# Routed experts of rank 8 and up: four lists of 32 tokens in TensorE's columns instead of one list of 64

**Trace summary.** One profiled execution on the slowest core, in us unless ns is written; L12 is line 12 of the kernel. 1 busy time (PEld: TensorE's weight loads), 2 busy tenths in 40 slices (PEclk: granted clock), 3 DMA queues, 4 the chain that ended last, 5 costly groups with the idle time before them and its releaser, 6 DMA issues.

```text
span 151.6 us, 2408 instructions; the slowest of 8 cores (148.8 to 151.6 us)
## 1 busy us (share of the span) xinstructions
PE 134.1 (88%) x963; PEld 78.2 (52%) x963; DVE 56.4 (37%) x164; ACT 38.8 (26%) x84; POOL 58.0 (38%) x83
## 2 busy tenths in 40 slices
PE   0599899899799996999969999987989999989990
PEld 0378675545587553754445666646753433623320
DVE  0999892258519631202021211147050560200303
ACT  4979891130224021011010211211004232010000
POOL 6919887384588657475578100002010000000000
PEclk9999999999999999999999999999999999999999
DMA  3889999999970889987888499999999999300000
GB/s 58 231 213 222 311 366 318 337 332 387 274 273 31 222 219 317 253 212 242 282 214 267 117 426 251 318 309 337 348 329 344 344 348 339 141 0 0 2 9 19
DMA packets 7360, 36.24 MB, mean 239 GB/s; under 512 B 1193, under 2 KB 1714, under 8 KB 4786
## 3 DMA queue, kind: packets, MB, share of 16 engines
q1 hardware_dynamic: 4178, 23.36, 47.9%
q0 software_dynamic: 2880, 12.59, 27.6%
q10 hardware_dynamic: 288, 0.10, 0.3%
HBM read 35.98 MB, written 0.07 MB: 238 GB/s over the span
## 4 chain that ended last, share of the span: by engine, by line
PE 64%; issue 13%; DVE 8%; POOL 5%; another core or an unknown queue 4%; ACT 3%; DMA 2%; POOLq 0%; DVEq 0%
PE bank L1247 9%; PE bank L1300 9%; PE bank L929 8%; PE bank L1140 7%; PE bank L1037 5%; PE bank L945 5%; PE bank L1162 4%; PE bank L1056 4%; POOL rstd L375 3%; PE bank L1032 2%; POOL block L382 2%; DMA edges_i<-in_edges 2%; PE bank L1150 2%; DVE block L630 2%
## 5 line engine op out<-in xcount | busy, mean ns | idle before, releaser
L396 POOL DMA_INDIRECT block<-in_experts,w_rows x24 | 23.0, 956 | 12.9 <-DMA block<-in_experts,w_rows 8.7
L929 PE MATMUL bank<-block 128*128 128x256 f16 x128 | 17.0, 291 | 5.9 <-DVE block L630 5.9
L929 PEld LDWEIGHTS bank<-block 128*128 128x128 f16 x128 | 13.0, 104 | 10.7 <-issue 7.7
L375 POOL TENSOR_TENSOR rstd<-var_eps,minus_half 128x1 f32<-128x1 f32 x7 | 4.6, 666 | 31.1 <-DVE var_eps L614 22.2
L1037 PE MATMUL bank<-zT,block 128*64 128x256 f32 x128 | 15.4, 385 | 0.0
L630 DVE TENSOR_TENSOR block<-edges_h,nodes 128x2048 f16<-128x2048 f16 x13 | 15.1, 1221 | 0.1
L1140 PE MATMUL bank<-block,z_light 128*64 128x256 f32 x96 | 11.6, 384 | 1.4 <-DVE g L732 1.4
L382 POOL DMA_INDIRECT block<-in_w,w_rows x8 | 10.0, 1250 | 4.9 <-ACT rank_row L494 3.1
L1037 PEld LDWEIGHTS bank<-zT,block 128*64 128x64 f32 x128 | 8.6, 136 | 5.8 <-issue 2.0
L1300 PE MATMUL bank<-block,zT 128*64 128x512 f32 x48 | 10.5, 594 | 0.7 <-ACT zT L584 0.7
L1140 PEld LDWEIGHTS bank<-block,z_light 128*64 128x64 f32 x96 | 6.6, 136 | 6.6 <-DVE g L732 2.2
(11 more groups left out here) (241 smaller groups left out, 180.2 us busy)
## 6 DMA issues: line engine op xcount, KB each, us to landing
block<-in_late SPq DMA_DIRECT2D x12, 1024.0 KB, 15.5
slab<-in_late SPq DMA_DIRECT2D x5, 1024.0 KB, 21.6
slab<-in_gcn_w SPq DMA_DIRECT2D x1, 1024.0 KB, 10.2
slab<-in_sage_r SPq DMA_DIRECT2D x1, 1024.0 KB
slab<-in_sage_l SPq DMA_DIRECT2D x1, 1024.0 KB
shared_w<-in_shared SPq DMA_DIRECT2D x1, 768.0 KB, 13.4
x<-in_x SPq DMA_DIRECT2D x1, 512.0 KB, 6.4
block<-in_experts,w_rows POOLq DMA_INDIRECT x24, 5.1
```

Source lines behind the costliest of these rows:

```text
L396: nc.gpsimd.indirect_dma_start(out=pair_w(p)[:, e * EXPERT_W:(e + 1) * EXPERT_W], out_offset=None, in_=experts_in, in_offset=bass.Indirect ...
L929: last = nc.tensor.matmul(cnt[t][:, 0:TOKENS], columns[:, j, t * P:(t + 1) * P], columns[:, HOT_COLS + j, :], start=start and j == 0, stop ...
```

**Old kernel.**

- device time, median of 3: 152.02 us
- the profiled execution's own time: 153.52 us
- its span, slowest core: 151.6 us (all cores 148.8 to 151.6)
- granted TensorE clock, mean of each core: 0.993 to 1.000
- TensorE matmuls busy: 134.1 us, 88% of the span
- VectorE / ScalarE / GpSimd busy: 56.4 / 38.8 / 58.0 us
- first light matmul starts, last one ends: 77.30 us, 99.22 us
- idle time of TensorE before light up products, all six steps: 1.4 us
- HBM read: 35.98 MB, 238 GB/s over the span

**Task.**

```python
scores = jax.nn.softmax(x @ g_w.T, axis=-1)
_, idx = jax.lax.top_k(scores + gate_bias, 6)          # 6 of 64 experts for each token
rweights = jnp.take_along_axis(scores, idx, axis=-1)
h1 = jnp.einsum('nd,nde->ne', x_rep, w1[flat_idx])     # 512 -> 64
h3 = jnp.einsum('nd,nde->ne', x_rep, w3[flat_idx])
out = jnp.einsum('ne,ned->nd', jax.nn.silu(h1) * h3, w2[flat_idx])   # 64 -> 512
# each routed output is weighted by rweights and summed; two shared experts see every token
```

**Change tried.** Ranks 8 to 29 (11 pairs) are split in four groups of six consecutive ranks (the last has four). Each group has a list of up to 32 tokens, which lies in 32 of TensorE's columns. In each of three rounds one pair of every group is computed: four, four and three pairs. The membership of a token in the four lists is counted by one number with a digit of three bits for each group, made from the picked experts, then split by a bitwise and. The pairs fetched ahead are 15 instead of 16. The rounds are ordered otherwise on TensorE, with 20 matmuls (`keep_clock`) whose results nobody reads. The loads of the late weights follow the new rounds.

```diff
-HEAD_PAIRS, FIXED_PAIRS, ALL_PAIRS = 4, 16, 32
+HEAD_PAIRS, FIXED_PAIRS, ALL_PAIRS = 4, 15, 32
-QUADS = (FIXED_PAIRS - HEAD_PAIRS) // 2
-LIGHT = 64
+LISTS, LIST, ROUNDS = 4, 32, 3
+LIST_RANKS = 2 * ROUNDS
+LIGHT_ROUNDS = [[p for p in (HEAD_PAIRS + 1 + ROUNDS * g + i for g in range(LISTS)) if p <= FIXED_PAIRS] for i in range(ROUNDS)]
+LIGHT_ORDER = [p for pairs in LIGHT_ROUNDS for p in pairs]
+DIGITS, DIGIT_BITS = LISTS + 1, 3
...
-            sp.wait_ge(pair_landed[FIXED_PAIRS], 32)
+            sp.wait_ge(pair_landed[LIGHT_ORDER[-1]], 32)
...
             for b in range(1, 4):
-                sp.wait_ge(light_down_done, 2 * b)
+                sp.wait_ge(light_down_done, b)
...
-            nc.scalar.activation(z_light[:], misc[0][:, TOKENS:].rearrange("p (c n) -> p c n", c=CHUNKS),
-                                 ACT.Copy).then_inc(z_light_ready, 1)
+            nc.scalar.activation(z_light, in_chunks(misc[0][:]), ACT.Copy).then_inc(z_light_ready, 1)
...
-            for q in range(QUADS):
+            for q in range(ROUNDS):
                 light_silu(q)
-                if q:
-                    copy_gT(q - 1)
-            copy_gT(QUADS - 1)
+                copy_gT(q)
...
-                for unread, row, picks in ((not_top, near_row, near_picks), (replaced, far_row, far_picks)):
-                    step.append(count(nc.vector.scalar_tensor_tensor(
-                        unread[:, t, :], picked[:, t, :], top[:, t, TOP_K - 1:TOP_K], row[:],
-                        ALU.is_ge, ALU.mult, accum_out=picks[:, t:t + 1])))
...
+                last = count(nc.vector.scalar_tensor_tensor(not_top[:, t, :], picked[:, t, :], top[:, t, TOP_K - 1:TOP_K], digit_row[:],
+                                                            ALU.is_ge, ALU.mult, accum_out=picks[:, t:t + 1]))
+            done(last)
+            link(nc.vector.tensor_copy(picks_i[:], picks[:]))
+            dve.wait_ge(helpers_done, 3)
+            link(nc.vector.tensor_tensor(picks_of[:], picks_i[:].unsqueeze(2).to_broadcast([P, TILES, DIGITS]),
+                                         digit_mask[:].unsqueeze(1).to_broadcast([P, TILES, DIGITS]), ALU.bitwise_and))
+            nc.vector.tensor_scalar(marks[:], picks_of[:], 1.0, None, ALU.min).then_inc(marked, 1)
+            light_found = count(nc.vector.tensor_scalar(light[:], picks_of[:], 1.0, None, ALU.min))
...
             for c in range(CHUNKS):
                 for t in range(TILES):
-                    last = nc.tensor.matmul(misc[0][:, TOKENS + c * LIGHT:TOKENS + (c + 1) * LIGHT], z[:, t, c * P:(c + 1) * P],
-                                            light_rows[:, t, 0:LIGHT].bitcast(F32), start=t == 0, stop=t == TILES - 1)
+                    last = nc.tensor.matmul(misc[0][:, c * P:(c + 1) * P], z[:, t, c * P:(c + 1) * P],
+                                            light_rows[:, t, :].bitcast(F32), start=t == 0, stop=t == TILES - 1)
...
                 for c in range(CHUNKS):
-                    for h in range(HALVES):
+                    for k, p in enumerate(LIGHT_ROUNDS[q]):
...
-                        last = nc.tensor.matmul(light_up_ps[q % 2][h * LIGHT:(h + 1) * LIGHT, 0:TOKENS], z_light[:, c, :], w,
-                                                start=c == 0, stop=c == CHUNKS - 1)
+                        last = nc.tensor.matmul(light_up_ps[q % 2][k * LIST:(k + 1) * LIST, 0:TOKENS], z_light[:, c, k * LIST:(k + 1) * LIST],
+                                                w, start=c == 0, stop=c == CHUNKS - 1)
...
-                            last = nc.tensor.matmul(light_y_ps[half][h * LIGHT:(h + 1) * LIGHT, 0:WIDE],
-                                                    gT[q % 2][lanes, e * P + h * LIGHT:e * P + (h + 1) * LIGHT], w[lanes, :],
-                                                    start=q == 0 and e == 0, stop=q == QUADS - 1 and e == 1)
+                            last = nc.tensor.matmul(light_y_ps[half][k * LIST:(k + 1) * LIST, 0:WIDE],
+                                                    gT[q % 2][lanes, e * P + k * LIST:e * P + (k + 1) * LIST], w[lanes, :],
+                                                    start=q == 0 and e == 0, stop=q == rounds - 1 and e == 1)
...
             light_up(0)
             pair_down(4)
-            for q in range(1, QUADS):
-                light_up(q)
-                light_turn(q - 1)
-                if q > 1:
-                    light_down(q - 2)
-            light_turn(QUADS - 1)
-            light_down(QUADS - 2)
+            light_up(1)
+            light_turn(0)
+            light_down(0)
+            light_turn(1)
+            light_down(1)
+            keep_clock(pair_ps[1], 12)
+            light_up(2)
+            keep_clock(pair_ps[1], 8)
+            light_turn(2)
             rest = load_rest(pe)
-            light_down(QUADS - 1)
+            light_down(2)
```

More of the change, by code:

```diff
@@ L10 @@
 I32 = mybir.dt.int32
+I16 = mybir.dt.int16
 U32 = mybir.dt.uint32
@@ L82, in build @@
         gcn_w, sage_r, sage_l = slab[0], slab[1], slab[2]
-        block_w = [sb(f"block{i}", [P, BLOCK_W]) for i in range(FIXED_PAIRS // BLOCK_PAIRS)]
+        block_w = [sb(f"block{i}", [P, BLOCK_W]) for i in range(1 + ROUNDS)]
         shared_w = sb("shared_w", [P, PAIR_W])
@@ L88, in pair_w @@
                 return shared_w[:]
-            b, at = divmod(p - 1, BLOCK_PAIRS)
+            b, at = divmod(p - 1 if p <= HEAD_PAIRS else HEAD_PAIRS + LIGHT_ORDER.index(p), BLOCK_PAIRS)
             return block_w[b][:, at * PAIR_W:(at + 1) * PAIR_W]
@@ L132, in build @@
         by_rank_r = sb("by_rank_r", [P, EXPERTS], F32R)
-        rank_diag = sb("rank_diag", [EXPERTS, EXPERTS], BF16)
-        rank_row = sb("rank_row", [P, EXPERTS])
+        digit_diag = sb("digit_diag", [EXPERTS, EXPERTS], BF16)
+        digit_of = sb("digit_of", [EXPERTS, EXPERTS], BF16)
+        digit_of_i = digit_of[:].bitcast(I16)
+        digit = sb("digit", [EXPERTS, 1])
+        digit_row = sb("digit_row", [P, EXPERTS])
+        digit_mask = sb("digit_mask", [P, DIGITS], I32)
+        digit_mask_f = sb("digit_mask_f", [P, DIGITS + 1], BF16)
         w13_rows = sb("w13_rows", [P, EXPERTS], I32)
         w2_rows = sb("w2_rows", [P, ALL_PAIRS], I32)
-        near_row = sb("near_row", [P, EXPERTS])
-        far_row = sb("far_row", [P, EXPERTS])
         place_off = sb("place_off", [P, P])
@@ L187, in build @@
         combT = sb("combT", [P, TOKENS], F32R)
[L188 to L192, removed]
+        picks = sb("picks", [P, TILES])
+        picks_i = sb("picks_i", [P, TILES], I32)
+        picks_of = sb("picks_of", [P, TILES, DIGITS], I32)
+        light = sb("light", [P, TILES, DIGITS])
+        marks = sb("marks", [P, TILES, DIGITS], BF16)
+        light_at = sb("light_at", [P, TILES, LISTS])
         light_rows = sb("light_rows", [P, TILES, P], F32R)
         light_rowsT = linked[:].bitcast(F32)
-        light_over = sb("light_over", [1, 1])
+        light_over = sb("light_over", [1, DIGITS])
+        rest_f = sb("rest_f", [1, 1])
         rest_i = sb("rest_i", [1, 1], I32)
         comb_light = sb("comb_light", [P, P], F32R)
-        comb_quad = sb("comb_quad", [P, QUADS, 2])
-        z_light = sb("z_light", [P, CHUNKS, LIGHT])
-        covered = sb("covered", [P, TILES])
+        comb_quad = sb("comb_quad", [P, LIST_RANKS])
+        z_light = z[:, 0, :].rearrange("p (c n) -> p c n", c=CHUNKS)
+        covered = sb("covered", [P, TILES, LISTS])
         rest_row = sb("rest_row", [P, TILES, EXPERTS])
@@ L235, in build @@
         gcn_ps = turn
-        ranks_ps = flip[0]
+        ranks_ps, digits_ps = flip[0], flip[1]
         logits_ps = bank[6]
@@ L256, in build @@
         rank_made = sem("rank_made")
[L257 removed]
+        by_rank_done, ranks_ready, rows_ready, sel_done = sem("by_rank_done"), sem("ranks_ready"), sem("rows_ready"), sem("sel_done")
         act_chain = sem("act_chain")
@@ L292, in build, with places_ps @@
         block = ctx.enter_context(nc.Block())
+        def places_ps(first, count):
+            at = misc[1][:, first * DIGITS:(first + count) * DIGITS]
+            return at.rearrange("p (t g) -> p t g", t=count)
         def tile_of(a, t):
@@ L364, in _ @@
             nc.gpsimd.tensor_scalar(earlier[:], iota_f[:], expert_id[:], None, ALU.is_lt).then_inc(pool_const, 1)
+            nc.gpsimd.memset(digit_of[:, 0:NEAR], 0.0)
+            link(nc.gpsimd.iota(digit_of_i[:, NEAR:NEAR + LISTS * LIST_RANKS], [[DIGIT_BITS << 7, LISTS], [0, LIST_RANKS]],
+                                base=127 << 7, channel_multiplier=0))
+            nc.gpsimd.memset(digit_of[:, FAR:], float(1 << DIGIT_BITS * LISTS)).then_inc(pool_const, 1)
             nc.gpsimd.memset(ones_f[:], 1.0).then_inc(helpers_done, 1)
@@ L406, in _ @@
                 fetch(p, pair_w(p), pair_landed[p])
-            pool.wait_ge(rows_ready, 4)
-            nc.gpsimd.tensor_scalar(near_row[:], rank_row[:], float(NEAR), None, ALU.is_ge).then_inc(rank_rows_done, 1)
```

(103 more changed lines are left out.)

4 lines of the change are left out of this document (2 added, 2 removed).

**After the run.** New time over old: 0.969, so faster.

The changed kernel takes 147.7 us (median of 10 runs, 147.28 to 151.41) beside 153.82 us for the kernel before in the same 10 rounds. The ratio is 0.969, with a 95% interval from 0.963 to 0.975: 3.1% faster. It is taken over the fast runs of both kernels alone, while the two medians are over all ten, so their quotient (0.960) is another number. The experiments further down ran on chips that granted TensorE a mean clock of only about 0.85 on most or all cores (0.81 in the stage of interest), in the kernel before too, which took 171 us there; each of them is therefore compared with the kernel before on the same chip, and stages are compared between cores of the same granted clock.

The account below looks back on a forecast made before the run. TensorE bounds the light stage: rounds 9.3, transpositions 1.4, filler 2.4, handovers 2.0 and last heavy down product 1.9 us make 17 instead of 21.9 us; less 0.3 us routing, saving 4.6 to 5.5 us. Predicted 147.0 us, between 145.0 and 150.0.

Parts of the forecast that it names:

- TensorE bounds the stage, and what it saves moves the end: Light stage, 77.3 to 99.2 us: TensorE works without waiting after the start, at full clock; the tail moves up whole.
- A round costs what a step did: Light rounds: if four 32-column matmuls overlap, up product 1.9 us, down product 1.2 us, 9.3 us for three rounds.
- Transpositions 1.4 us: Light stage: the transpositions of the three rounds take 1.4 us, after 0.44 us for one before.
- Handovers 2.0 us: Light stage: handover to ScalarE and VectorE, two multiplications of 277 ns and copies, no longer hidden by the shorter pipeline, 2.0 us.
- Filler matmuls 2.4 us, 20 at 0.12 us: Light stage: 20 clock-keeping matmuls at 0.12 us each take 2.4 us, from 9.7 us for 74.
- 0.3 us lost in the routing work ahead: Routing work before the light stage: somewhat more small VectorE operations and a wider copy, 0.3 us subtracted.
- The weights don't hold it up, and the late ones start 3 us earlier: Weight fetches: last lands about 82 us, third round begins after 87 us; late weights start about 3 us earlier.
- The danger named: Light rounds: 32-column blocks run only two at a time, adding some 7 us, kernel 154 us; slower by over 2%: 0.08.
- its upper figure of 5.5 us: Whole kernel: upper end of the forecast saving of 4.6 to 5.5 us.

**Why the prediction was right, and which of its sizes were off.**

The kernel became faster because TensorE, which bounds it where the change acts, works on up to four blocks of 32 columns at once: in stretches of 0.1 us inside an up product mostly 8 instructions are under way, of 382 ns each (core 0), where before there were 4 of 384 ns (core 5). A round of four pairs takes the time that a step of two pairs took before (32 instructions in 1.86 us, 16 in 1.88 us), so three rounds do what six steps did, and the stage fell from 21.9 to 16.5 us. With the same instructions issued list by list, so that the blocks overlap little, the stage grew by 8.7 us and the kernel took 172.95 us instead of 164.89 us on the same chip, more than the 171.08 us of the kernel before. That is the main cause, and it is shown. The down products agree: 32 instructions of 64 rows by 32 columns took 1.10 us, where 16 of 64 rows by 64 columns took 1.02 us before.

Step by step:

- *TensorE bounds the stage, and what it saves moves the end.* Held. On core 0 the stage became 5.4 us shorter, and the span fell from 149.2 to 144.0 us, by 5.2 us.
- *A round costs what a step did: 1.9 us for an up product, 1.2 us for a down product, 9.3 us in all.* Held: 3 x 1.86 and 1.10 + 1.10 + 1.15 us, 8.9 us.
- *Transpositions 1.4 us.* Mis-sized: 0.61 us each, 1.8 us in all. The 0.44 us read for one before are counted from the end of the product ahead of it; the timeline shows it start 0.17 us earlier and last 0.61 us in all (82.87 to 83.48 us, core 5). Now one starts 0.07 us before the end of the product ahead and lasts 0.66 us (83.12 to 83.78 us, the same core).
- *Handovers 2.0 us.* Somewhat too large: three waits for ScalarE's copy, 1.5 us together.
- *Filler matmuls 2.4 us, 20 at 0.12 us.* Held: 1.42 + 0.98 us on the path, though the 9.7 us for 74 from which the 0.12 us was taken give 0.13 us. As a price of having them it is too high at the full clock: without them the stage took 15.0 us, only 1.4 us less, since the last 8 cover a wait for VectorE. With the clock at 0.85 on all cores the kernel took 162.47 instead of 164.89 us without them.
- *0.3 us lost in the routing work ahead.* The size was near, 0.4 us on core 0 (the stage starts at 75.01 instead of 74.60 us), but the place was wrong. From the router's product to the light stage both kernels take 32.5 us on core 0, so the further small operations on VectorE cost nothing there; the router's product itself started 0.4 us later (42.51 instead of 42.09 us). Of the cores that had no such wait before, only core 6 shows one in the routing work, 0.7 us. On core 0 the 0.4 us are there early in the kernel (the second fetch of weights starts at 13.76 instead of 13.35 us), and why is open. The product that makes the addresses of the weights ran there at 9.99 instead of 9.10 us, behind 24 matmuls that took 5.10 instead of 4.30 us; but on core 1 it ran 0.4 us earlier than before, with the light stage starting at 74.93 instead of 74.97 us, and over the cores these 24 took 4.2 to 5.3 us before and 4.1 to 5.3 us after the change.
- *The weights don't hold it up, and the late ones start 3 us earlier.* The first half held: with 15 pairs fetched ahead no core waited for weights in the stage. The dropped pair has a part in this: with 16 pairs three of the five cores at the full clock waited 0.7, 1.3 and 2.2 us. The second half missed: on the slowest core the last fetch started only 1.7 us earlier, since a pair is two fetches of 0.95 us, and the late weights 0.9 us (84.2 instead of 85.1 us; 0.8 to 2.6 us over all cores). It did not matter, as TensorE waits for none of them in the tail.
- *The danger named: blocks of 32 columns run only two at a time, 154 us.* It didn't happen. The size was wrong as well: its own terms (1.9 us for each up product and 0.8 us for each down product, three times) add up to 8.1 us and not to some 7 us. And with two lists issued first and then the other two, an up product took 2.75 us and not 3.8 us, since the second two began 0.88 us after the first two and not after 1.86 us.

The sum was 17 us for the stage and the measured 16.45 us. Its misses went both ways: 0.4 us too much for the products and some 0.5 us too much for the handovers, 0.4 us too little for the transpositions. The forecast saving was 5.0 us (152.02 to 147.0 us), and the span of the slowest core fell by 5.0 us (151.6 to 146.6 us); the ratio forecast was 0.967, the measured one 0.969. That it came so close is part luck, since the prediction's own terms (21.9 less 17 and 0.3 us) give 4.6 us, its upper figure of 5.5 us has no term behind it, and the slowest core's waits ahead of the stage, which the sum doesn't contain, fell from 2.8 to 2.3 us.

**What to carry to other kernels.**

Where TensorE bounds a stage with many small products that share a short list of rows, try sorting them into blocks of columns (or of rows and columns) and issuing them round robin, so that neighbouring instructions lie in different blocks: here the up products of the light stage fell from 11.2 us in six steps to 5.6 us in three rounds, and with the same instructions issued block by block the stage took 8.7 us more. The number of instructions was a poor measure of an up product's time here, and the number that one block got a good one: 32, 24 and 16 instructions, 8 for each block, took 1.86, 1.86 and 1.88 us. A chain that becomes shorter can uncover its handovers between engines, as the 1.5 us of waits for ScalarE here, so price them when the pipeline loses depth. Test filler matmuls by leaving them out, looking at the granted clock and the time together: here they cost 1.4 us of the stage where the clock was granted in full and 2.4 us of the kernel where it was at 0.85, and the granted clock didn't move in either. Look at the waits of every core and not only of the slowest: fetching one pair more left the kernel's time as it was, and yet made three cores wait up to 2.2 us.

**What the runs showed of the hardware.**

- In the up products, issued round robin, each block got 8 instructions with 256 float32 columns of moving data, and each of them took about 0.23 us at a granted clock of 1.00, whether two, three or four blocks ran: 16 instructions on two blocks of 64 columns in 1.88 us in four of the six steps, 1.95 and 1.73 us in the other two (kernel before, core 5, L1140), 24 on three blocks of 32 columns and 32 on four in 1.86 us (changed kernel, core 5, L1173). Where the clock was 0.81 in the stage, 24 and 32 took 2.23 and 2.24 us, 0.28 us for each.
- Matmuls for another block began while the earlier block still had about four slots to go. With a slot as the time of one instruction of a block, the lists next in order began 3.8 of 8 slots after the first ones, in the first round with two lists after two lists (0.88 us, core 6) and with list after list (1.06 us at the lower clock, core 0). Two lists after two lists took 2.75 us, which is 11.8 slots where 16 would be the strict sum and 8 the full overlap; list after list took 19.4 slots where 32 would be the sum. A down product has only four instructions for a block, and its order made no difference beyond 0.04 us (1.13 against 1.10 us for two lists at a time, 1.33 against 1.29 us list by list at the lower clock). What holds the later instructions back until then was not seen.
- The first 24 matmuls of the kernel (256 float16 columns) took 4.1 to 5.3 us on the eight cores, in both kernels; 24 of the same form took 2.79 us later (core 0, from 18.34 us). The granted clock reads 1.00 in both stretches. On core 0 the instructions under way in half a microsecond rose from 4 or 5 to 7 at 8.0 us before the change and not before 10 us after it, on core 5 at 9.0 us before the change. What sets this moment was not tried, and the spread of the times over the cores of one kernel (1.1 us) is larger than the 0.8 us between the kernels on core 0.
- The slowest core (5) lost 2.8 us before the change and 2.3 us after it ahead of the light stage, to waits behind ScalarE. After the change its activation of the first routed pair started at 57.69 us, 9.07 us after its last work, though TensorE had done its product some 5 us earlier. Core 7 had such waits too (2.4 us before, 1.6 us after), core 6 one of 0.7 us after, the cores 0 to 4 none. What held ScalarE back stays open.
